# VectorE turns the probabilities of a windowed attention, values lie in pairs of 32-row shifts, and the first unit is split in two

**Profile.** How to read it: one execution, slowest core, us unless ns; L and a number is a source line. 1 busy time by engine, 2 the same in 40 slices (tenths; PEclk the granted TensorE clock), 3 DMA queues, 4 the chain that set the end, 5 groups by cost and what they waited for, 6 DMA issues and landing times.

```text
span 224.1 us, 5019 instructions; the slowest of 8 cores (223.0 to 224.1 us)
## 1 busy us (share of the span) xinstructions
PE 213.1 (95%) x2007; PEld 145.4 (65%) x2007; DVE 153.8 (69%) x265; ACT 134.3 (60%) x226; POOL 106.7 (48%) x138
## 2 busy tenths in 40 slices
PE   7979999899999999999999998998999999999994
PEld 2665567686899975777799995853444444444553
DVE  5672669992511178889854536679999899899443
ACT  2415568576611048997743242429999799798440
POOL 4202139988178013555870910093999997020000
PEclk9999999999999999999999999999999999999999
DMA  4959699925997000000000000000051000000000
GB/s 141 262 171 252 143 285 283 210 48 184 226 215 122 3 0 3 0 3 0 4 0 3 0 0 3 1 0 3 23 159 32 0 3 0 3 0 0 3 1 23
DMA packets 12694, 15.77 MB, mean 70 GB/s; under 512 B 864, under 2 KB 9600, under 8 KB 12288
## 3 DMA queue, kind: packets, MB, share of 16 engines
q1 hardware_dynamic: 12672, 15.46, 27.9%
HBM read 12.49 MB, written 2.97 MB: 69 GB/s over the span
## 4 chain that ended last, share of the span: by engine, by line
PE 65%; ACT 15%; DVE 11%; issue 4%; POOL 4%; DVEq 0%; ACTq 0%
PE ps L729 13%; PE ps L978 7%; PE ps L719 6%; ACT arena L1225 6%; ACT arena L1230 6%; PE ps L939 5%; PE ps L666 5%; PE ps L662 5%; PE ps L683 4%; PE ps L631 4%; PE ps L600 3%; PE ps L697 2%; PE ps L985 2%; DVE sm L1352 1%; POOL sm L455 1%
## 5 line engine op out<-in xcount | busy, mean ns | idle before, releaser
L1553 DVE RECIPROCAL arena<-ps 128x257 f32<-128x257 f32 x32 | 54.5, 1753 | 4.0 <-PE ps L939 4.0
L978 PE MATMUL ps<-arena,pt 128*64 128x257 f32 x256 | 34.6, 392 | 0.0
L729 PE MATMUL ps<-wvo,arena 128*128 128x128 f32 x256 | 31.3, 278 | 0.0
L455 POOL TENSOR_TENSOR sm<-sm,mx 128x512 f32<-128x512 f32 x16 | 16.7, 1044 | 30.3 <-DVE mx L1356 30.0
L729 PEld LDWEIGHTS ps<-wvo,arena 128*128 128x128 f32 x256 | 29.6, 192 | 1.0 <-issue 0.2
L1225 ACT ACTIVATE arena<-ps 128x771 f32<-128x771 f32 x32 | 26.0, 813 | 5.3 <-PE ps L939 5.3
L1230 ACT ACTIVATE arena<-arena 128x771 f32<-128x771 f32 x32 | 27.1, 846 | 0.8
L978 PEld LDWEIGHTS ps<-arena,pt 128*64 128x64 f32 x256 | 15.6, 136 | 15.0 <-issue 9.7
L939 PE MATMUL ps<-xw,kbuf 32*128 32x257 f32 x256 | 22.9, 427 | 1.5 <-ACT arena L1225 1.4
L1369 DVE COPY arena<-ps 128x512 f32<-128x512 f32 x16 | 10.9, 688 | 19.5 <-PE ps L719 19.5
L450 POOL TENSOR_TENSOR rm<-rm,mask 128x512 f32<-128x512 f32 x12 | 13.5, 1148 | 20.7 <-DMA rm<-relative 20.7
(11 more groups left out here) (188 smaller groups left out, 357.1 us busy)
## 6 DMA issues: line engine op xcount, KB each, us to landing
rm<-relative SPq DMA_DIRECT2D x12, 256.0 KB, 5.7
xw<-normalised SPq DMA_DIRECT2D x4, 512.0 KB, 10.9
relative<-fbuf SPq DMA_DIRECT2D x6, 264.0 KB, 2.8
rest_in<-in_rest SPq DMA_DIRECT2D x1, 1543.5 KB, 15.8
band<-in_band SPq DMA_DIRECT2D x1, 1028.0 KB, 8.9
xw<-rotated SPq DMA_DIRECT2D x8, 128.5 KB, 2.9
rm<-relative SPq DMA_DIRECT2D x8, 128.0 KB, 3.4
arena<-in_value SPq DMA_DIRECT2D x1, 1024.0 KB, 10.4
```

What stands on the lines that cost most here:

```text
L455: g.tensor_tensor(sm[:, n % 2], sm[:, n % 2], over_window, ALU.subtract).then_inc(sub_done, 1)
L729: mm = t.matmul(ps[:, Y_BANKS[c * 2 + k // 2], (k % 2) * P:(k % 2 + 1) * P], zh[:, h, k * P:(k + 1) * P], wvo[:, h, :], start=(h == 0), st ...
L978: mm = t.matmul(ps[h * D:(h + 1) * D, Z_BANKS[pair], 0:NQ], wf[:, quad % 2, r, jb].rearrange("p a d -> p (a d)"), r_buf[:, jb, r, :], star ...
L1553: d.reciprocal(r_buf[:, s % BLK, ACT_ROWS, :], ps[:, DVE_BANKS[s % 2], 0:NQ]).then_inc(r_dve, 1)
```

**Old kernel.**

- time, median of 2 runs: 226.85 us (226.44 to 227.26)
- time of the profiled execution: 225.96 us
- its span on the slowest core: 224.1 us (cores 223.0 to 224.1)
- TensorE busy: 213.1 us, 95%
- VectorE busy: 153.8 us, 69%
- ScalarE busy: 134.3 us, 60%
- GpSimd busy: 106.7 us, 48%
- chain that ended last: TensorE 65%, ScalarE 15%, VectorE 11%, GpSimd 4%
- granted TensorE clock: full in all 40 slices

**Computes.**

```python
# attention with 16 heads of 64, on layernorm(x)
content = einsum('bthd,bThd->bhtT', q + content_bias, k)
relative = einsum('bthd,Ttd->bhtT', q + relative_bias, enc[idx] @ W_rel + b_rel)
attn = (content + relative) / sqrt(1024), with -10000 where |t - T| > 16
out = einsum('bhtT,bThd->bthd', softmax(attn), v) @ W_o + b_o
# mix, on layernorm(x)
r = sigmoid((mu_r * x + (1 - mu_r) * x_prev) @ W_r.T)
out = r * (square(relu((mu_k * x + (1 - mu_k) * x_prev) @ W_k.T)) @ W_v.T)
# each layer: x = x + layer(layernorm(x))
```

**Change tried.** VectorE turns the probabilities in 32 x 32 squares, from buffer to buffer, in place of TensorE and ScalarE's copy. So each window's first and second 32 tokens lie on the same 32 partitions, at two places of the free dimension (`SHIFTS`). The tokens are loaded in two shifts to match (`xs`). A step of `weigh_values` is now one block with all 16 heads: eight products of 32 rows and 512 columns, two added up in each of four banks (0 to 3), where it was eight products of 64 rows and 128 columns into two banks for half the heads. ScalarE copies three of the four banks, VectorE the fourth. The first unit of four blocks becomes two of two. The calls are put in another order on every engine, with the scores of the second chunk between the weighing steps of the first; the load of `rest` moves behind those of the windows. Below is the core of the diff; of the old order of calls most lines are left out, since they stand above.

```diff
-NW = CH // SUB
+WINS = P // SUB
+SHIFTS = WIN // SUB
...
-UNITS = [(0, 4), (4, 2), (6, 2)]
-
-UNIT_BANKS = [(3, 4), (0, 1), (2, 3)]
+UNITS = [(0, 2), (2, 2), (4, 2), (6, 2)]
+
+UNIT_BANKS = [(3, 4), (5, 6), (0, 1), (2, 3)]
+MID_BANKS = [(5, 6), (5, 6), (0, 1), (2, 3)]
 R_BANKS = ((2, 5, 0, 1), (6, 3, 4, 5))
-R_LATE = {4: 0, 5: 3, 6: 5, 7: 3}
-AHEAD = (5, 2)
-FOLD_AT = (4, 6)
-STEP_BANKS = ((5, 0), (0, 5))
-Y_BANKS = (4, 7, 7, 4)
-TURN_BANKS = {NP_ - 3: 2, NC * NP_ - 5: 0, NC * NP_ - 2: 2, NC * NP_ - 1: 2}
+R_LATE = {4: 3, 5: 5, 6: 3, 7: 3}
+AHEAD = 4
+FOLD_AT = (4, 7)
+STEP_BANKS = (0, 1, 2, 3)
+Y_BANKS = (4, 7, 4, 7)
...
-        xw = sb("xw", [P, NC * NW * E + 2 * (NQ - OWN) * NP_])
-        xwin = xw[:, 0:NC * NW * E].rearrange("p (c w e) -> p c w e", c=NC, w=NW)
+        xw = sb("xw", [P, (QUADS + NP_) * NQ])
+        xs = xw[:, 0:SHIFTS * BLK * E].rearrange("p (s k e) -> p s k e", s=SHIFTS, k=BLK)
...
+        turned_probs = pt[:].rearrange("p g (k h s t) -> p g k h s t", k=CB, h=2, s=SHIFTS)
...
-        STEPS = [(k, 0) for k in range(CB)] + [(k, 1) for k in range(CB)]
-        NS = len(STEPS)
-
-        def step_view(v, par):
-
-            k, half = STEPS[v]
-            return zh[:, half * NP_ + par:(half + 1) * NP_:2, k * P:(k + 1) * P].rearrange("p g (w t) -> p w g t", t=SUB)
+        SIDES = ((0, 3), (3, WINS))
+
+        def step_view(k, side):
+
+            return zh[:, :, k * P:(k + 1) * P].rearrange("p h (w t) -> p w h t", t=SUB)[:, slice(*SIDES[side])]
+
+        def step_banks(side):
+
+            lo, hi = SIDES[side]
+            return ps[:, STEP_BANKS[lo]:STEP_BANKS[hi - 1] + 1, :].rearrange("p w (h t) -> p w h t", t=SUB)
...
-            sp.dma_start(rest_in[:], ins["rest"]).then_inc(rest_loaded, 16)
...
-                src = bass.AP(tensor=xn_dram.tensor, offset=c * CH * E, ap=[[E, WIN], [SUB * E, NW], [1, E]])
-                for par in range(2):
-                    sp.dma_start(xwin[par * WIN:(par + 1) * WIN, c], src).then_inc(win_in[c], 16)
+                for shift in range(SHIFTS):
+                    src = bass.AP(tensor=xn_dram.tensor, offset=(c * CH + shift * SUB) * E, ap=[[E, P], [P * E, CB], [1, E]])
+                    sp.dma_start(xs[:, shift, c * CB:(c + 1) * CB], src).then_inc(win_in[c], 16)
...
+            sp.dma_start(rest_in[:], ins["rest"]).then_inc(rest_loaded, 16)
...
+            def add_late_masks(half, first, last):
+
+                g.wait_ge(rm_in_late[half], 64)
+                for k in range(first, last):
+                    add_mask(k, half)
+
+            for n in range(NP_ - 1):
+                sub_max(n)
+                if n == 1:
+                    norm(0)
+                if n == 0:
+                    g.wait_ge(rm_in[2], 64)
+                    add_mask(1, 1)
+                if n == 1:
+                    add_mask(3, 1)
+                if n >= 2:
+                    norm(n - 1)
+                if n == NP_ - 3:
+                    add_late_masks(0, CB, CB + 1)
+                if n == NP_ - 2:
...
-            def turn_probs(c, p):
-                n = c * NP_ + p
-                t.wait_ge(norm_done, n + 1)
...
-                for k in range(CB):
-                    mm = t.transpose(ps[:, TURN_BANKS.get(n, 7), k * P:(k + 1) * P], pr_bufs[n % 3][:, k].rearrange("p h w -> p (h w)"), ident[:])
-                mm.then_inc(pt_ps, 1)
...
-            def weigh_values(c, v):
-
-                n = c * NS + v
-                k, half = STEPS[v]
-                need(t, ze_ev, n - 1)
-                need(t, zo_ev, n - 1)
-                for w in range(P // SUB):
-                    win = k * (P // SUB) + w
-                    for par in range(2):
-                        rows = slice(par * WIN, (par + 1) * WIN)
-                        mm = t.matmul(ps[:, STEP_BANKS[c][v % 2] + par, w * P:(w + 1) * P].rearrange("p (g t) -> p g t", t=SUB),
-                                      xwin[rows, c, win, :], pt[rows, half * 4:half * 4 + 4, win * SUB:(win + 1) * SUB],
-                                      start=True, stop=True)
+            def weigh_values(c, k):
+
+                n = c * CB + k
+                t.wait_ge(pt_ev, (c + 1) * NP_)
+                need(t, ze_ev, n)
+                need(t, zo_ev, n)
+                for shift in range(SHIFTS):
+                    for w in range(WINS):
+                        rows = slice(w * SUB, (w + 1) * SUB)
+                        mm = t.matmul(ps[:, STEP_BANKS[w], :].rearrange("p (g h t) -> p g h t", h=2, t=SUB),
+                                      xs[rows, shift, c * CB + k, :], turned_probs[rows, :, k, :, shift, :],
+                                      start=(shift == 0), stop=(shift == SHIFTS - 1))
                 mm.then_inc(pv_ps, 1)

             def values_out(c, k, heads=range(H)):
-                n = c * NS + CB * (heads[-1] >= NP_) + k + 1
+                n = c * CB + k + 1
...
+            relative(CB)
+            proj(0, AHEAD - 1)
+            relative(CB + 1)
+            for p in range(NP_):
+                if p == 0:
                     t.wait_ge(r_ev, HALVES * CB + 2)
...
+                scores(0, p)
+                if p == FOLD_AT[0]:
+                    t.wait_ge(value_loaded, 16)
                     t.wait_ge(r_ev, HALVES * CB + CB)
...
+                    value_weights(0)
+                proj((p + AHEAD) // NP_, (p + AHEAD) % NP_)
+                if p < 2:
+                    t.wait_ge(r_ev, HALVES * CB + 2 + p)
+                    relative(CB + 2 + p)
+                if p == FOLD_AT[1]:
+                    t.wait_ge(wvo_ev, 2)
+                    value_weights(1)
+            scores(1, 0)
+            scores(1, 1)
+            t.wait_ge(win_in[0], 32)
+            t.wait_ge(wvo_ev, 4)
+            t.wait_ge(q_ev, NP_ + AHEAD)
+            t.wait_ge(k_ev, NP_ + AHEAD)
+            weigh_values(0, 0)
+            scores(1, 2)
+            weigh_values(0, 1)
+            values_out(0, 0)
+            weigh_values(0, 2)
+            scores(1, 3)
+            weigh_values(0, 3)
+            values_out(0, 1)
+            t.wait_ge(ze_ev, CB)
+            t.wait_ge(zo_ev, CB)
+            proj(1, 4)
+            scores(1, 4)
+            proj(1, 5)
+            turn_in(0)
+            scores(1, 5)
+            values_out(0, 2, range(NP_))
+            t.wait_ge(rest_loaded, 16)
+            gate_key(0)
+            proj(1, 6)
+            scores(1, 6)
+            value(0)
+            proj(1, 7)
+            scores(1, 7)
+            values_out(0, 2, range(NP_, H))
+            values_out(0, 3)
+            t.wait_ge(s_added, NC * NP_)
+            turn_mid(0)
+            t.wait_ge(win_in[1], 32)
+            t.wait_ge(q_ev, NC * NP_)
+            t.wait_ge(k_ev, NC * NP_)
+            weigh_values(1, 0)
+            project(0)
+            weigh_values(1, 1)
+            t.wait_ge(b_v, 1)
+            turn_in(1)
+            t.wait_ge(f_gate, 1)
+            values_out(1, 0)
+            turn_keys(0)
+            t.wait_ge(key_kept, 1)
+            gate_key(1)
+            weigh_values(1, 2)
+            value(1)
+            values_out(1, 1)
+            turn_mid(1)
+            weigh_values(1, 3)
+            project(1)
+            t.wait_ge(x1_done, 2)
+            values_out(1, 2, range(NP_))
+            t.wait_ge(ze_ev, NC * CB)
+            t.wait_ge(zo_ev, NC * CB)
+            turn_in(2)
+            values_out(1, 2, range(NP_, H))
+            turn_keys(1)
+            gate_key(2)
+            values_out(1, 3, range(NP_))
+            value(2)
+            values_out(1, 3, range(NP_, H))
...
-                need(a, pt_ps, n - 2)
+                need(a, pt_ev, n - 2)
                 a.activation(pr_bufs[n % 3], sm[:, p % 2].rearrange("p k w h -> p k h w"), ACT.Exp, scale=SCALE).then_inc(exp_done, 1)
-
-            def evac_probs(c, p):
-                a.wait_ge(pt_ps, c * NP_ + p + 1)
-                a.copy(pt[:, p, :], ps[:, TURN_BANKS.get(c * NP_ + p, 7), :]).then_inc(pt_ev, 1)

             def evac_value_weights(k):
                 a.wait_ge(wvo_ps, k + 1)
                 for par in range(2):
                     a.copy(wvo[:, HH * k + par:HH * (k + 1):2, :], ps[:, 3 + par, :].rearrange("p (h e) -> p h e", e=E)).then_inc(wvo_ev, 1)

-            def evac_even(c, v):
-                a.wait_ge(pv_ps, c * NS + v + 1)
+            def evac_even(c, k):
+                a.wait_ge(pv_ps, c * CB + k + 1)
                 need(a, y_ps, 2 * c)
-                a.copy(step_view(v, 0), ps[:, STEP_BANKS[c][v % 2], :].rearrange("p (w g t) -> p w g t", g=NP_ // 2, t=SUB)).then_inc(ze_ev, 1)
+                a.copy(step_view(k, 0), step_banks(0)).then_inc(ze_ev, 1)
...
+            for p in range(NP_ - 1):
+                exp_s(0, p)
+                if p + 1 == FOLD_AT[0]:
+                    evac_value_weights(0)
+                evac_proj((p + 1 + AHEAD) // NP_, (p + 1 + AHEAD) % NP_)
+            evac_value_weights(1)
+            exp_s(0, NP_ - 1)
```

(217 more changed lines are left out.)

244 lines of the change are left out of this document (28 added, 216 removed).

**Predicted.** TensorE was taken to bound the kernel where the change acts, but not everywhere. Losing 9.3 us of turns and 6.3 us of weighing gives 15 to 16 us less; 11.5 us were to arrive: 215.4 us, range 206 to 223 us.

**Effect.** Run time went up by 8.7%.

The changed kernel took 247.29 us (median of 11), the kernel before 227.64 us on the same chips: ratio 1.0875, interval 1.0836 to 1.0914. It is 20 us slower. In some executions, whatever the kernel, some of the cores show a lower granted clock than the others and take longer; ratios and intervals leave such executions out, medians and ranges do not. The profiled execution spans 245.5 us where it spanned 224.1 us.

What follows compares the result with a forecast made beforehand.

Steps and rivals of the forecast that it cites:

- TensorE's turns of the probabilities go, some 9 us: On TensorE, turning the probabilities is taken away: 9.3 us for 60 of the 64.
- The weighing falls from 17.7 to 11.4 us: On TensorE, weighing becomes 64 matmuls of 512 columns on four row groups, at doubled 89 ns: 6.3 us go.
- VectorE gets 5.6 us more: On VectorE, sixteen turns at 0.69 us add 11.0 us, less half of the 10.9 us of copies.
- The slow turn: On VectorE, turns of say 2 us add 32 us, kernel about 232 us; slower by over 2% had 0.07.
- As both halves interleave, most of it lies under TensorE's work: Most of VectorE's 5.6 us more should lie under TensorE's first-half work, as both halves of the tokens interleave.
- The weighing waits for one set of banks, small operations are added: First-half VectorE turns add about 3 us, weighing waits for banks, first-unit splitting adds 1 to 2 us; 11.5 of 15.5 arrive.

**Why the prediction was wrong.**

It forecast 215.4 us from less work on TensorE and an overlap of the two chunks. The kernel took 247.3 us. **The main cause is that TensorE waits**: up to the last product with the folded weights its idle time rose from 4.3 to 25.9 us, which is the 21.4 us of the loss, while its busy time, which was to fall by 15.5 us, stayed (131.9 and 131.7 us).

- *TensorE's turns of the probabilities go, some 9 us.* Right: none is left, and they had taken 10.0 us in all.
- *The weighing falls from 17.7 to 11.4 us.* Wrong by a count. The profile has two records for each float32 product (256 for the 128 calls before), so the 64 new calls are 128 records. By the row it used, 89 ns for 257 columns, doubled, that is 22.8 us and no saving; it measured 18.9 us, or 15.8 us at the 1.97 us of a step at the full clock. By columns the work is the same: 64 rows by 128 columns, two at once, against 32 rows by 512 columns, four at once. This takes 7.5 us from the saving; most of the rest went because the same products took 6.4 us longer at the lower clock (those with the folded weights, the scores, and those of the mix layer and the third layer's keys together 69.8 us where they took 63.4 us).
- *VectorE gets 5.6 us more.* Right: sixteen turns are 10.9 us and its copies fell from 10.9 to 5.5 us. The slow turn that was named as the strongest way to lose did not come: a turn took 0.68 us. In a kernel with the turns in the old order of calls, turning only 32 of 512 columns in the second chunk gained 1 us at most (238.0 and 239.0 us in the lower two of four executions, 239.2 us with whole turns). The Trainium skill, "VectorE: DVE Perf Modes", section "The three transpose paths", agrees on the form: it has VectorE turn squares of 32 x 32 only, into SBUF. The change lays the tokens in shifts to match such squares.
- *As both halves interleave, most of it lies under TensorE's work.* This step failed most. The sum took the engines' busy times and not the order of each queue. Banks 0 to 3 belong to the weighing steps as well as to the projections, so pairs 4 to 7 of the second chunk are projected behind the first chunk's weighing. Their scores started 6.3, 12.4 and 6.6 us apart, and something else held each of the later three: pair 5's projection is evicted by ScalarE only behind the exponential of pair 4, a round trip through four engines; pair 6 is projected only behind mix products that wait for VectorE; pair 7's projection is evicted only behind a sigmoid that waited 4.4 us for VectorE. With projections and evictions one pair earlier and the mix products behind the scores the kernel took 236.6 us: **this order of calls cost 9.3 us of the 20 us**. How much each of the three waits costs is not shown.
- *The weighing waits for one set of banks, small operations are added; 4 us in all were taken off the gain for such things.* Undersized. The other 10 to 12 us are lost in either order: the kernel with the projections earlier still took 236.6 us, and one with VectorE's turns and the four-bank steps in the old order of calls took 239.2 us, where the kernel before takes 227 us. In the latter TensorE did 1.45 us of work in the 10 us in which the second chunk's softmax ended: a step over all 16 heads needs every pair, where the old steps needed half of them. Two kernels took that need away, one by steps of half the heads (248.8 us), one by reading old data for the last pairs (235.0 and 238.1 us on its two cores at the higher clock, against 235.1 to 237.2 us). Both times the second step waited instead, 7.1 and 6.5 us, for VectorE's copy out of the one set of banks, which stood in its queue behind the softmax. So neither the need for all pairs nor the one set is shown as the cause alone; that they hold each other up is argued from these two waits. An earlier copy was not tried, and how these 10 to 12 us divide stays open.
- *The clock.* The prediction has nothing on it: the granted clock fell to 0.50 from 65 to 69 us, behind a wait of 7.6 us, and was 0.95 to 0.97 over the span. With idle products in the gaps it was 0.985 or more, and the kernel took 246.2 us (243.1 to 247.1), about 2 us less by the ratios and not clear of noise. It is a consequence, and a small part of the loss at most.
- *The start of the weighing.* The 7.6 us ahead of the first weighing are not a cause that can be taken away alone. With GpSimd's late masks moved behind the first chunk that start came 4.6 us earlier and the kernel took 247.5 us, because the second chunk's additions, which need these masks, then waited for them.

**What to carry to other kernels.**

Before work is interleaved, follow one item through all queues: what stood ahead of it on each engine decided here, and not how full the engines were. An operation that covers more of the work at once needs all of it finished and more banks at once; ask what the engine did in the meantime before. Count a profile's records against the calls in the code before a mean is multiplied.

**What the runs showed of the hardware.**

Four row groups pay in the number of products at once, not in less work. A step of 16 records (eight products) of 32 rows by 512 columns took 1.97 us, 123 ns each, where a record of 128 rows by 512 columns took 430 ns (two in 0.86 us): 3.5 times. The Trainium skill, "TensorE: Matmul & The Clock Gate", section "Part 3: Packing small matmuls — row/col tiling", measured 3.07 times for four row tiles of that width; this trace shows more.

The granted clock has two levels, 2.4 GHz and 1.2 GHz. At 0.50 a weighing step took 3.79 us and at 1.00 1.97 us, so a kernel that starts to wait pays a second time where the next work is on the chain. Here, with waits all around, giving the clock back moved the time by some 2 us, less than the runs can tell from nothing.
